# A vision tower with routed experts: one VectorE reorder, gathers issued in halves, and a last norm held whole in SBUF

### What does this kernel compute?

```python
h = tok_ref(x, gamma, beta, W, b)            # shifts, norm over the image, 8x8 patches -> [64, 169, 128]
h = layernorm(h + attn_ref(h, ...))          # 8 heads, per image
# experts
probs = softmax(x_flat @ Wr, axis=0)
vals, idx = top_k(probs.T, 1024)             # 8 experts
hidden = gelu(einsum('ecd,edf->ecf', x_flat[idx], W1) + b1)
out_e = einsum('ecf,efd->ecd', hidden, W2) + b2
output = zeros.at[idx].add(vals[..., None] * out_e)
h = layernorm(h + output)
```

### What was edited?

Three parts. In the tower, VectorE takes the maxima of the second phase after it has normalised the attention output (`on`) and before it transposes it (`oT`); the small operation on the last norm's sum (`ve2`), which GpSimd's power waits for, goes behind `on` too. In the experts' stage, the eight gathers of an expert are issued in two halves with the scatters of the half before between them. In the last norm, the whole of the rows has its place in SBUF: all loads are issued at once, in eight pieces of 4, 6, 14, 14, 14, 14, 12 and 7 columns, the columns are normalised in place and stored from there, and the shares of the engines vary with the piece.

```diff
             if score:
                 maxima(0)
-            if last:
-                dve.wait_ge(s_ss, L + 1)
-                edge(dve, q, s_rs2, L)
-                V.tensor_scalar(ve2[:], ss[:], 1.0 / E, LN_EPS, ALU.mult, ALU.add).then_inc(s_vz2, 1)
             if att:
...
                                oinv[:].unsqueeze(3).to_broadcast([KP, 2, 6, DH]), ALU.mult).then_inc(s_on, 1)
+            if last:
+                dve.wait_ge(s_ss, L + 1)
+                edge(dve, q, s_rs2, L)
+                V.tensor_scalar(ve2[:], ss[:], 1.0 / E, LN_EPS, ALU.mult, ALU.add).then_inc(s_vz2, 1)
+            if score:
+                maxima(1)
+            if att:
                 dve.wait_ge(s_on, a + 1)
                 edge(dve, q, s_wo, a)
                 V.transpose(oT[:], on[:].rearrange("p b c -> p (b c)")).then_inc(s_oT, 1)
-            if score:
-                maxima(1)
...
-    CT = 12
-    NCH = FR // CT
-    ON_ACT, ON_POOL = 10, 1
+    PIECES = [(0, 4), (4, 10), (10, 24), (24, 38), (38, 52), (52, 66), (66, 78), (78, FR)]
+    NCH = len(PIECES)
...
-    fin = sb("fin", [128, 4, CT + 1, E])
-    fout = sb("fout", [128, 3, CT + 1, E])
+    fin = sb("fin", [128, FR + 1, E])
...
+    def shares(n):
+
+        rows = tokens(n)
+        on_act, on_pool = {14: (11, 2), 12: (9, 2), 7: (3, 0), 6: (4, 1), 4: (3, 0)}[len(rows)]
+        return rows[0:on_act], rows[on_act:on_act + on_pool], rows[on_act + on_pool:]
...
         for n in range(NCH):
-            if n >= 4:
-                normed(n - 4)
-            sp.dma_start(fin[:, n % 4, 0:CT], piece(acc_dram, n)).then_inc(s_fl[n % 4], 16)
-            if n == NCH - 1:
-                sp.dma_start(fin[0:REST, n % 4, CT], acc_dram[128 * FR:NTOK, :]).then_inc(s_fl[n % 4], 16)
-            if n >= 3:
-                store(n - 3)
-        for n in range(NCH - 3, NCH):
-            store(n)
+            a, b = PIECES[n]
+            sp.dma_start(fin[:, a:b], piece(acc_dram, n)).then_inc(s_fl[n], 16)
+        sp.dma_start(fin[0:REST, FR], acc_dram[128 * FR:NTOK, :]).then_inc(s_fl[NCH - 1], 16)
+        for n in range(NCH):
+            a, b = PIECES[n]
             for s in (s_fa, s_fp, s_fv):
-                sp.wait_ge(s, n + 1)
+                if s is not s_fp:
+                    sp.wait_ge(s, n + 1)
+                elif shares(n)[1]:
+                    sp.wait_ge(s, sum(1 for m in range(n + 1) if shares(m)[1]))
+            sp.dma_start(piece(out, n), fin[:, a:b]).then_inc(s_fs, 16)
...
-        def gather(q, p):
+        def gather(q, p, half):
 
             e = 2 * q + p
-            pool.wait_ge(s_idx, e + 2)
-            w(pool, s_xp, 2 * e)
-            held()
-            for k in range(NB):
+            if half == 0:
+                pool.wait_ge(s_idx, e + 2)
+                w(pool, s_xp, 2 * e)
+                held()
+            for k in range(half * NBLK, (half + 1) * NBLK):
...
                 if u == 0 and index:
-                    gather(q, p)
+                    gather(q, p, 0)
+                    if not second:
+                        gather(q, p, 1)
                 if second:
...
+                    if u == 0 and index:
+                        gather(q, p, 1)
```

More of the change, by code:

```diff
@@ L769, in experts @@
     yw = sb("yw", [128, 2, NBLK, E])
-    fin = sb("fin", [128, 4, CT + 1, E])
-    fout = sb("fout", [128, 3, CT + 1, E])
[L772 to L777, removed]
+    fin = sb("fin", [128, FR + 1, E])
+    f6 = sb("f6", [128, FR + 1, 6])
+    fmv = sb("fmv", [128, FR + 1, 2])
+    fve = sb("fve", [128, FR + 1])
+    frs = sb("frs", [128, FR + 1])
+    fnm = sb("fnm", [128, FR + 1])
+    half = sb("half", [128, FR + 1])
     b1e = sb("b1e", [128, 2, 4])
@@ L825, in experts @@
     s_sc = [sem(f"s_scattered{p}") for p in range(2)]
-    s_fl = [sem(f"s_fin_loaded{n}") for n in range(4)]
+    s_fl = [sem(f"s_fin_loaded{n}") for n in range(NCH)]
     s_f6 = sem("s_fin_stats")
@@ L832, in experts @@
     s_fv = sem("s_fin_dve")
-    s_fs = [sem(f"s_fin_stored{n}") for n in range(3)]
+    s_fs = sem("s_fin_stored")
     consts = [(tri, "tri"), (reset, "reset"), (slots, "slots"),
@@ L866, in piece, with whole @@
     def piece(d, n):
-        return d[0:128 * FR, :].rearrange("(p t) e -> p t e", p=128)[:, n * CT:(n + 1) * CT, :]
+        a, b = PIECES[n]
+        return d[0:128 * FR, :].rearrange("(p t) e -> p t e", p=128)[:, a:b, :]
     def tokens(n):
-        return [(128, t) for t in range(CT)] + ([(REST, CT)] if n == NCH - 1 else [])
+        return [(128, t) for t in range(*PIECES[n])] + ([(REST, FR)] if n == NCH - 1 else [])
+    def shares(n):
+        rows = tokens(n)
+        on_act, on_pool = {14: (11, 2), 12: (9, 2), 7: (3, 0), 6: (4, 1), 4: (3, 0)}[len(rows)]
+        return rows[0:on_act], rows[on_act:on_act + on_pool], rows[on_act + on_pool:]
+    def whole(t, n):
+        a, b = PIECES[n]
+        return t[:, a:b + (n == NCH - 1)]
     block = ctx.enter_context(nc.Block())
@@ L902, in _ @@
             sp.wait_ge(s_sc[p], 16 * NBLK * NEXP)
-        def normed(n):
-            for s in (s_fa, s_fp, s_fv):
-                sp.wait_ge(s, n + 1)
[L908 to L912, removed]
-            if n >= 4:
-                normed(n - 4)
-            sp.dma_start(fin[:, n % 4, 0:CT], piece(acc_dram, n)).then_inc(s_fl[n % 4], 16)
-            if n == NCH - 1:
-                sp.dma_start(fin[0:REST, n % 4, CT], acc_dram[128 * FR:NTOK, :]).then_inc(s_fl[n % 4], 16)
-            if n >= 3:
-                store(n - 3)
-        for n in range(NCH - 3, NCH):
-            store(n)
-        sp.dma_start(out[128 * FR:NTOK, :], fout[0:REST, (NCH - 1) % 3, CT]).then_inc(s_fs[(NCH - 1) % 3], 16)
-        for k in range(3):
-            sp.wait_ge(s_fs[k], 16 * (len(range(k, NCH, 3)) + (k == (NCH - 1) % 3)))
+        for n in range(NCH):
+            a, b = PIECES[n]
+            sp.dma_start(fin[:, a:b], piece(acc_dram, n)).then_inc(s_fl[n], 16)
+        sp.dma_start(fin[0:REST, FR], acc_dram[128 * FR:NTOK, :]).then_inc(s_fl[NCH - 1], 16)
+        for n in range(NCH):
+            a, b = PIECES[n]
+            for s in (s_fa, s_fp, s_fv):
+                if s is not s_fp:
[3 more added lines that the diff above has]
+            sp.dma_start(piece(out, n), fin[:, a:b]).then_inc(s_fs, 16)
+        sp.dma_start(out[128 * FR:NTOK, :], fin[0:REST, FR]).then_inc(s_fs, 16)
+        sp.wait_ge(s_fs, 16 * (NCH + 1))
     @block.gpsimd
@@ L971, in _ @@
             pool.wait_ge(s_f6, 3 * n + 3)
[L972 to L979, removed]
+            nc.gpsimd.tensor_tensor(whole(frs, n), whole(fve, n), whole(half, n), ALU.pow).then_inc(s_fr, 1)
+            if shares(n)[1]:
+                pool.wait_ge(s_fr, n + 1)
+                for p, t in shares(n)[1]:
+                    ins = nc.gpsimd.tensor_scalar(fin[0:p, t, :], fin[0:p, t, :], fmv[0:p, t, 0:1], frs[0:p, t:t + 1],
+                                                  ALU.subtract, ALU.mult)
+                ins.then_inc(s_fp, 1)
     @block.tensor
@@ L1123, in _ @@
             act.wait_ge(s_fn, n + 1)
[L1124 to L1128, removed]
+            for p, t in shares(n)[0]:
+                ins = activation(fin[0:p, t, :], fin[0:p, t, :], ACT.Identity, bias=fnm[0:p, t:t + 1], scale=frs[0:p, t:t + 1])
             ins.then_inc(s_fa, 1)
@@ L1320, in stats @@
         def stats(n):
-            dve.wait_ge(s_fl[n % 4], 16 * (n // 4 + 1 + (n == NCH - 1)))
+            dve.wait_ge(s_fl[n], 16 * (1 + (n == NCH - 1)))
             for p, t in tokens(n):
-                ins = V.bn_stats(f6[0:p, t, :], fin[0:p, n % 4, t, :])
+                ins = V.bn_stats(f6[0:p, t, :], fin[0:p, t, :])
             ins.then_inc(s_f6, 1)
[L1325 to L1328, removed]
             dve.wait_ge(s_f6, 3 * n + 1)
             for p, t in tokens(n):
-                ins = V.bn_aggr(fmv[0:p, n % 3, t, :], f6[0:p, t, :])
+                ins = V.bn_aggr(fmv[0:p, t, :], f6[0:p, t, :])
             ins.then_inc(s_f6, 1)
             dve.wait_ge(s_f6, 3 * n + 2)
+            a, b = PIECES[n]
             if n == NCH - 1:
-                V.tensor_scalar(fve[0:REST, n % 3, CT:CT + 1], fmv[0:REST, n % 3, CT:CT + 1, 1], LN_EPS, None, ALU.add)
-            V.tensor_scalar(fve[:, n % 3, 0:CT], fmv[:, n % 3, 0:CT, 1], LN_EPS, None, ALU.add).then_inc(s_f6, 1)
+                V.tensor_scalar(fve[0:REST, FR:FR + 1], fmv[0:REST, FR:FR + 1, 1], LN_EPS, None, ALU.add)
+            V.tensor_scalar(fve[:, a:b], fmv[:, a:b, 1], LN_EPS, None, ALU.add).then_inc(s_f6, 1)
         stats(0)
@@ L1342, in _ @@
             dve.wait_ge(s_fr, n + 1)
[L1343 to L1349, removed]
+            a, b = PIECES[n]
+            if n == NCH - 1:
+                V.scalar_tensor_tensor(fnm[0:REST, FR:FR + 1], fmv[0:REST, FR:FR + 1, 0], -1.0, frs[0:REST, FR:FR + 1], ALU.mult,
+                                       ALU.mult)
+            V.scalar_tensor_tensor(fnm[:, a:b], fmv[:, a:b, 0], -1.0, frs[:, a:b], ALU.mult, ALU.mult).then_inc(s_fn, 1)
```

(3 more changed lines are left out.)

### What does the profiler show before the change?

How to read it: one execution, slowest core, us unless ns; L and a number is a source line. 1 busy time by engine, 2 the same in 40 slices (tenths; PEclk the granted TensorE clock), 3 DMA queues, 4 the chain that set the end, 5 groups by cost and what they waited for, 6 DMA issues and landing times. The chain is left out here.

```text
span 1158.9 us, 27444 instructions
## 1 busy us (share of the span) xinstructions
PE 874.9 (75%) x9913; PEld 699.1 (60%) x9913; DVE 722.2 (62%) x2100; ACT 440.0 (38%) x1073; POOL 518.7 (45%) x749
## 2 busy tenths in 40 slices
PE   5899999999999999999999999721115877777500
PEld 4777777777777777777777777511114655555400
DVE  5477777777777777777777776436775433333145
ACT  0344544545445455454454544300002322222117
POOL 4544444444435435444445442000002777777655
PEclk8899999999999999999999999755556988888855
DMA  6000020020020020020000000045000233333347
GB/s 220 1 5 12 12 60 12 10 62 12 9 63 12 9 62 9 11 63 8 11 12 9 12 8 12 11 122 203 0 0 18 58 57 57 55 57 55 30 128 271
DMA packets 55377, 53.22 MB, mean 46 GB/s; under 512 B 18783, under 2 KB 50464, under 8 KB 55000
## 3 DMA queue, kind: packets, MB, share of 16 engines
q1 hardware_dynamic: 43992, 43.17, 12.2%
q0 software_dynamic: 11264, 8.40, 5.5%
HBM read 35.58 MB, written 21.50 MB: 49 GB/s over the span
## 5 line engine op out<-in xcount | busy, mean ns | idle before, releaser
L497 ACT ACTIVATE pT<-ring 85x680 f32<-85x680 f32 x256 | 187.7, 733 | 342.3 <-PE ring L358 342.2
L614 DVE TENSOR_REDUCE mp<-ring 85x4 f32<-85x676 f32 x256 | 217.5, 850 | 59.6 <-PE ring L353 54.1
L353 PE MATMUL ring<-ks,qs 32*85 32x170 f32 x2048 | 209.5, 320 | 41.1 <-DVE mp L614 39.9
L358 PE MATMUL ring<-qs,ks 32*85 32x170 f32 x2048 | 212.0, 323 | 1.4 <-ACT pT L497 0.8
L353 PEld LDWEIGHTS ring<-ks,qs 32*85 32x85 f32 x2048 | 134.0, 148 | 98.9 <-DVE mp L614 57.5
L281 POOL TENSOR_TENSOR gx<-xz,tokpack 128x169 f32<-128x169 f32 x320 | 162.8, 534 | 6.8 <-DMA tokpack<-in_tokpack 6.8
L358 PEld LDWEIGHTS ring<-qs,ks 32*85 32x85 f32 x2048 | 135.5, 150 | 3.2 <-ACT pT L497 1.7
L298 POOL TENSOR_TENSOR rs<-ve,mhalf 85x2 f32<-85x2 f32 x64 | 46.6, 728 | 188.2 <-DVE ve L655 188.2
L945 POOL DMA_INDIRECT xg<-h_rows,idx x64 | 64.4, 1006 | 140.9 <-issue 134.3
L963 POOL DMA_INDIRECT acc_rows<-yw,sidx x64 | 103.1, 1610 | 36.7 <-issue 26.9
L377 PE MATMUL bank<-gx,tokpack 128*128 128x170 f32 x640 | 115.9, 312 | 0.1
(11 more groups left out here) (193 smaller groups left out, 1682.1 us busy)
## 6 DMA issues: line engine op xcount, KB each, us to landing
xz<-in_xz SPq DMA_DIRECT2D x64, 182.5 KB, 3.6
acc_rows<-h_rows SPq DMA_DIRECT2D x1, 5408.0 KB, 21.0
fin<-acc_rows SPq DMA_DIRECT2D x7, 768.0 KB, 5.6
out_tokens<-fout SPq DMA_DIRECT2D x7, 768.0 KB, 3.5
w<-in_W SPq DMA_DIRECT2D x16, 256.0 KB, 3.1
h_rows<-h SPq DMA_DIRECT2D x64, 42.5 KB
h_rows<-h SPq DMA_DIRECT2D x64, 42.0 KB
tokpack<-in_tokpack SPq DMA_DIRECT2D x1, 1165.0 KB, 7.4
```

What stands on the lines that cost most here:

```text
L353: plain = mm(ring[0:HT, u, t * TP:t * TP + TP], qs[rows, (r + 3) % 4, G, half(t)], ks[rows, (r + 3) % 4, G, :], start=True, stop=True)
L358: turned = mm(ring[0:HT, 2 + u, t * TP:t * TP + TP], ks[rows, (r + 2) % 4, G, half(t)], qs[rows, (r + 2) % 4, G, :], start=True, stop=True)
L497: activation(pT[:, r % 2, G, h:h + 2].rearrange("p h t c -> p h (t c)"), ring[0:HT, 2:4, 0:2 * TP], ACT.Exp).then_inc(s_e, 1)
L614: V.tensor_reduce(mp[:, :, G, at:at + 33:32].rearrange("p t h -> p h t"), ring[0:HT, 0:2, 0:2 * TP].rearrange("p h (t c) -> p h t c", t=2) ...
```

### What were the times without the change?

| | us |
|---|---|
| median of 3 runs | 1168.07 (1166.03 to 1172.47) |
| the profiled execution: time / span | 1160.83 / 1158.9 |
| busy: PE, DVE, POOL, ACT | 874.9, 722.2, 518.7, 440.0 |
| stretch 60 to 740 (tower): PE, DVE, POOL busy | 639.9, 502.1, 298.3 of 680 |
| stretch 870 to 1070 (experts): PE, POOL busy | 146.5, 136.4 of 200 |
| stretch 1114 to 1159 (last norm): ACT, DVE, POOL busy | 27.4, 27.2, 23.4 of 45 |

### What was predicted before the run?

The tower was taken to set most of the time, with TensorE waiting on VectorE once per image. Tower 16, experts 14 and last norm 4 us off 1168 us gave 1134 us, stated as 1135 us, range 1120 to 1153.

### Faster or slower?

The kernel now needs 4.0% less time.

| | us |
|---|---|
| median before, in the runs beside it | 1167.16 (1166.03 to 1172.47) |
| median after, 4 runs | 1122.26 (1118.6 to 1125.08) |
| ratio | 0.9595, 95% interval 0.9564 to 0.9626 |

The change takes 45 us off by the medians and 47 us by the ratio, which puts the kernel at 1119.9 us on 1167.16 us. The profiled executions differ by less, 35.9 us of span (1158.9 and 1123.0 us): the one of before (1160.83 us) was quicker than all four runs in the table, and the one of after (1125.08 us) was the slowest of its four.

The account below looks back on a forecast made before the run.

Parts of the forecast that it names:

- The tower: Tower, TensorE's wait for VectorE's second maxima: 0.25 us per image off the path, 16 us for 64 images.
- the price of the variance operation: Tower, VectorE: the small variance operation put ahead of the second maxima, an estimated 0.1 us.
- The other term, the turn: Tower, VectorE: the normalised output's turn, 0.38 us, taken out from ahead of the second maxima.
- cap on the gain: Tower: TensorE's idle 0.41 us before its third phase of scores caps the 0.25 us gain per image.
- the case for slower: Tower: GpSimd's later products hold TensorE's fourth phase 0.4 us, losing 10 us; with late gathers 1170 us; slower 0.03.
- The experts: Experts' stage, GpSimd: four gathers cover the scatters' 2.54 us wait; 2.3 us for each of six experts, 14 us.
- The fear that the second gathers land too late for TensorE: Experts' stage: gathers landing too late for TensorE, part of the slower case ending at 1170 us; slower 0.03.
- The last norm: Last stage: loads stop waiting for stores, VectorE's statistics then bound it; about 41 us against 45 us, 4 us less.

### Why the forecast had the direction right and the gain too small

**Main cause of the outcome.** The kernel takes 45 us less (ratio 0.9595, 0.9564 to 0.9626), and most of it comes from the tower: from the first to the last normalisation of the attention output it takes 665.6 us instead of 695.4 us, 29.8 us less. There TensorE gets VectorE's second maxima earlier in every image, since they no longer stand behind the turn (the transpose) of the normalised output, and in half of the images it also gets rid of a stall of 0.37 us in the normalisation. The experts' stage gives 14.4 us and the last norm 3.6 us, together 47.8 us by the traces. With the tower's second maxima put ahead of the turn alone the kernel took 23 us less by the ratio (0.9802) and 29 us by the medians, with only the small variance operation put behind the normalisation 9 us less (0.9926), with only the gathers in halves 14.5 us less (0.9876), and with only the new last norm 5.5 us less (0.9953).

**The tower: right place, wrong size; this is the step that failed.** The forecast said that TensorE waits once per image for the second maxima, 0.41 us, and that 0.25 us of it goes: the turn's 0.38 us, less an estimated 0.1 us for the variance operation. The place is right: TensorE's idle time behind the maxima fell from 39.9 to 4.1 us in all. The size is 0.46 us an image (11.06 to 10.60 us on average). The step that failed is the price of the variance operation: moving it was entered as a cost of 0.1 us, and that it also delays GpSimd's products, and so frees the normalisation from a stall behind them, was put at nothing. The cost is 0.07 us, and the stall that goes is worth 0.17 us an image, some 11 us of the tower's 30. The other term, the turn, was nearly right: 0.38 us against the 0.39 us measured.

- In half of the images (28 of 58, and one more took 0.53 us) the normalisation took 0.73 us instead of 0.36 us, and the row read for the forecast was one of the quick ones. TensorE's wait was then 0.79 us and not 0.41 us, so 0.41 us was no cap on the gain either. The next image in the trace of before has it (VectorE and TensorE), and the group of the normalisation between 60 and 740 us, whose mean of 527 ns is far from 360, tells it too:

```profile
416.40 0.73 DVE L630 TENSOR_TENSOR on<-oU,oinv 128x192 f32<-128x192 f32 x1
...
418.34 0.37 PE L353 MATMUL ring<-ks,qs 32*85 32x170 f32 x1 [0.79 <-DVE mp L614]
...
L630 DVE TENSOR_TENSOR on<-oU,oinv 128x192 f32<-128x192 f32 x62 | 32.7, 527 | 2.1
```

- In the stalled images the first of GpSimd's last two gamma products had begun 0.45 to 0.48 us before the normalisation, in the others 0.41 to 0.46 us. With the variance operation behind the normalisation GpSimd, which needs its result ahead of these products, comes too late to meet it, and the normalisation never took more than 0.53 us; that alone brought the mean step from 11.06 to 10.89 us, 0.17 us an image.
- The turn reads what the normalisation writes and waits for it, while the maxima read something else. Before, the turn started 0.39 us after the start of the normalisation and the maxima 0.31 us behind it (405.57, 405.96, 406.27 us). With the maxima first alone they start 0.28 us after the start of the normalisation, 0.42 us earlier, and take 0.85 instead of 0.82 us. So they end 0.39 us earlier, and the steps between images fell by 0.39 us, from 10.82 to 10.43 us and, where there is a stall, from 11.19 to 10.80 us.
- With both moves the maxima start 0.35 us after the start of the normalisation: the variance operation ahead of them costs 0.07 us. The steps are 10.50 us instead of the 10.43 us of an image without the stall.

These add up: 10.82 - 0.39 + 0.07 = 10.50 us for 44 of 59 steps, where half took 11.19 us before. The two halves are worth 35.7 us by themselves and 29.8 us together, for two reasons. The 0.07 us is paid only where no turn follows: with the turn behind it, the variance operation fits in the 0.11 us in which the turn waits, and the images take 10.82 us, not more. That is 0.07 x 64 = 4.5 us. And about every fourth step loses another 0.12 us, as the next paragraph shows, some 2 us. With that the difference of 5.9 us is covered as well as single traces can tell.

**Where the case for slower had a point.** The strongest way to a slower kernel that the forecast named was that GpSimd's later products slow VectorE ahead of the third maxima and hold TensorE's fourth phase. The first half happens: the operation `tb`, which stands just ahead of the third maxima and prepares what is added to the convolution's result, takes 0.71 us instead of 0.37 us in nearly every image, and the third maxima start 1.12 us after the start of TensorE's third phase instead of 0.87 us. TensorE's phase is not held by it: from its third phase to its fourth it is 2.12 us in either kernel (407.14 to 409.26 us before, 403.43 to 405.55 us after), and in most images VectorE, which used to idle 0.28 us ahead of the third maxima and 0.21 us ahead of the fourth, has made up for the delay by the fourth. In about every fourth image, where VectorE has three more small operations between the third and the fourth maxima, it has not: there the fourth maxima start 1.01 us after TensorE's fourth phase instead of 0.88 us, and the step is 10.85 us, where 10.50 us and the 0.23 us that such an image takes longer in the kernel before (11.05 against 10.82 us) make 10.73 us. With either half of the tower's change alone that extra is 0.23 us as before. So the stall was moved to an operation that has slack in three images of four, and costs some 0.12 us in the fourth; the forecast loss of 0.4 us in every image did not come.

The Trainium skill, SBUF — State Buffer, section "Who interferes with whom", says that a VectorE instruction with two SBUF inputs contends with a GpSimd instruction that reads SBUF, and that the one that comes second waits. The traces agree: the normalisation and `tb`, with two inputs in SBUF each, grow from 0.36 to 0.73 us and from 0.37 to 0.71 us beside the gamma products, and the maxima, which read PSUM, take 0.82 to 0.86 us wherever they stand. They also show which of the two waits: in the kernel before, GpSimd's two products take 1.14 to 1.19 us together in the 29 images whose normalisation is quick, and 0.97 to 0.99 us in the 28 in which they meet it and it is stalled.

**The experts.** The forecast counted 2.3 us for each of six experts, 14 us, because GpSimd had no other idle time and four gathers of 1.25 us cover a wait of 2.54 us. Measured: 14.4 us for the stage, and with this part alone 13.1 us. A steady expert takes 25.5 us instead of 28.2 us, a little more than forecast: the wait shrinks from 2.54 to 0.30 us, and the sixteen gathers and scatters themselves take about 0.4 us less, above all the first scatter behind the gathers (1.62 us instead of about 1.9 us). The fear that the second gathers land too late for TensorE was unfounded: in the steady stretch GpSimd's scatters, which need TensorE's results, never wait longer than the 0.30 us between two issues.

**The last norm.** The forecast said 4 us less, since VectorE's statistics (0.28 us a column) bound it and not the queues; 3.6 us were measured, and 41.6 us for the stage with this part alone. The size is right, the path only in part, so some of the match is luck. The forecast had VectorE busy to the end, 24 and 5 us, and then ScalarE's last 23 columns, 9 us, almost alone; with the 4.2 us from the first load to the first statistics before these terms that makes 42 us, and it said 41. In the trace VectorE sets only the start of ScalarE's long run, 16.1 us after the first load; from there ScalarE is the engine without a gap, 56 columns in 21.84 us, and 3.8 us of storing follow, 41.7 us together. VectorE's statistics were done 7 us before ScalarE's last column.

### What carries over to other kernels?

When an operation waits for its neighbour's result, moving an independent one between them saves the wait as well as the operation (here 0.11 us beside the turn's 0.31 us): count start to start, not durations. Before pricing a reorder from one timeline, compare the row with its group's mean, and look at the minimum and maximum: a mean of 527 ns beside a row of 0.36 us was a stall in half of the images that the reorder also removed. And an engine that does not bound a stage, here GpSimd in the tower, can be timed by when it is given its input, so that its contention falls on an operation with slack; check the slack in every kind of image, since here it was there in three of four.

### What did the runs show of the hardware that was not expected?

The two operations meet or miss each other by a hair: of the 58 normalisations between 60 and 700 us in the trace of before, the quick ones (0.36 us) started 0.41 to 0.44 us after the first of the two gamma products, but for one at 0.46 us, and the stalled ones (0.73 us) 0.45 to 0.48 us after it, but for one with another product beside it. So a few hundredths of a microsecond decide on 0.37 us, and half of the images lost it.

The start of the kernel varies with TensorE's clock. Busy time by engine from 36 to 60 us, with the granted clock behind it (PE, PEld, DVE, ACT, POOL, clock, the DMA engines' busy share, GB/s), before and after:

```profile
36.00:60.00 24.00, 20.72 (x210) 16.81 (x214) 13.06 (x37) 8.21 (x20) 11.22 (x21) 1.00 0.01 2
```

```profile
36.00:60.00 24.00, 20.57 (x95) 16.99 (x94) 7.70 (x22) 5.24 (x12) 8.56 (x16) 0.57 0.00 1
```

In the profiled execution of before, TensorE had its full 2.4 GHz in this stretch and did 210 matmuls; in that of after the granted clock was 0.57, mostly the lower level of 1.2 GHz, with 95 matmuls, and the first normalisation came at 72.9 us instead of 62.2 us. What decides it is open. Both traces have a granted clock of 0.50 from 30 to 35 us; from 35 to 40 us TensorE was busy for 3.29 us in that of before and for 2.77 us in that of after, but with only the gathers changed it was busy for 2.53 us there and was granted 0.91 from 40 to 50 us. That later start of the tower, 10.7 us, is most of why the two profiled spans differ by 35.9 us where the stages say 47.8 us. Whether the change has a part in it was not tried; the kernels with one part each show granted clocks of 0.67 to 0.91 from 40 to 50 us, those that leave the tower as it was included.
